# First layer's experts on pairs of samples, with three banks for the first product, gates spread by transfers and other slots for the attention's links

### What is the reference?

```python
# x: (16, 256, 128), W1: (8, 128, 512), W2: (8, 512, 128)
def _L0_ffn_ref(x, Wq, bq, Wk, bk, Wv, bv, Wo, bo, Wg, bg, W1, b1, W2, b2):
    q = x @ Wq + bq
    k = x @ Wk + bk
    v = x @ Wv + bv
    attn = jax.nn.softmax(jnp.einsum('bqh,bkh->bqk', q, k) * scale, axis=-1)
    a = jnp.einsum('bqk,bkh->bqh', attn, v) @ Wo + bo
    x = x + a
    gates = jax.nn.softmax(x @ Wg + bg, axis=-1)
    hmid = jax.nn.relu(jnp.einsum('bsh,ehd->bsed', x, W1) + b1)
    eout = jnp.einsum('bsed,edh->bseh', hmid, W2) + b2
    y = jnp.einsum('bse,bseh->bsh', gates, eout)
    return x + y

h = _layernorm(x, axis=-1) * (1 + cb) + sb
x = x + gb * _L0_ffn_ref(h, ...)
```

### What does the change do?

The experts take two samples at a time: a chunk is one product of 512 columns into one of three banks (1, 4, 5), 32 chunks a pair over two steps of 16 slots. The experts of a pair begin in step 2m+4, where a sample's began in step b+3. ScalarE's two passes, VectorE's subtraction, gating and GpSimd's sums each go over 512 columns; there are half as many. The gates of a sample are transposed once (16 rows), stored to a scratch tensor in HBM and read back with a broadcast into `G_b`, ahead of each expert. The attention's instructions stand in other slots, the scale of the scores moves into the writing of q, and the maximum is negated by the reduction that takes it. The steps of stage B are unrolled where a hardware loop ran the middle ones.

```diff
         def pe_b(pe):
-                    if k % 4 == 0 and chunks_slot(s, k, 4):
...
-                        for e in range(2):
-                            for t in range(NT):
-                                src = gates_b[:, p, t, 2 * q + e:2 * q + e + 1].to_broadcast([128, 128])
-                                ins = nc.tensor.transpose(banks[1][:, e * T + t * 128:e * T + (t + 1) * 128], src, ident)
-                        ins.then_inc(SB["ge_mm"], 1)
-                    if k == 1 and o is not None:
+                    if k == 2 and o is not None:
                         pe.wait_ge(SB["pt"], SB.n("pt", o + 1))
...
-                    if k == 4 and o is not None:
+                    if k == 6 and o is not None:
                         pe.wait_ge(SB["at"], SB.n("at", o + 1))
...
-                    if k == 5 and a is not None:
+                    if k == 6 and a is not None:
                         pe.wait_ge(SB["qk"], SB.n("qk", a + 1))
...
+                    if k == 4 and pair_done(i) is not None:
+                        f = pair_done(i)
+                        pe.wait_ge(SBP["s"], SBP.n("s", f * E0 + E0))
+                        pe.wait_ge(LB["h"], LB.n("h", i))
+                        for c in range(2 * NT):
+                            ins = nc.tensor.transpose(banks[0][:, c * 128:(c + 1) * 128],
+                                                      summed_b[f % 2][:, c * 128:(c + 1) * 128], ident)
+                        ins.then_inc(SBP["fs"], 1)
+                    if k == 9 and o is not None:
+                        pe.wait_ge(SB["xp"], SB.n("xp", o + 1))
...
+                        ins.then_inc(SB["lg_mm"], 1)
+                    if k == 10 and a is not None:
                         pe.wait_ge(SB["xp"], SB.n("xp", a))
...
                         ins.then_inc(SB["v_mm"], 1)
-                    if k == 10 and o is not None:
-                        pe.wait_ge(SB["xp"], SB.n("xp", o + 1))
...
-                    if k == 13 and a is not None:
+                    if k == 14 and o is not None:
+                        pe.wait_ge(SB["gt"], SB.n("gt", o * 3 + 3))
+                        nc.tensor.transpose(banks[0][0:NT * E0, 0:128], gates_b[:, o % 2, :], ident)\
+                            .then_inc(SB["gT_mm"], 1)
+                    if k == 14 and a is not None:
                         pe.wait_ge(SB["p"], SB.n("p", a * NT + NT))
...
-                    if k == 14 and n is not None:
-                        pe.wait_ge(SB["lg"], SB.n("lg", (n - 2) * 3 + 1))
-                        pe.wait_ge(SB["y"], SB.n("y", n - 3))
-                        norm_transpose(pe, LB, 0, n, p0, banks[0])
+                    if k == 15 and n is not None:
+                        if o is not None:
+                            pe.wait_ge(SB["gT"], SB.n("gT", o + 1))
+                        norm_transpose(pe, LB, 0, n, n % 2, banks[0])
+                    m, c = chunk_at(i, k, 0)
+                    if m is not None:
...
+                        pe.wait_ge(SBP["r"], SBP.n("r", m * CHUNKS + c - 2))
+                        w = slice(c * 128, (c + 1) * 128)
+                        product(h_banks[(m * CHUNKS + c) % 3][:, :], w1_hi[:, w], w1_lo[:, w],
+                                xp_hi[:, m % 2, :, :].rearrange("p a n -> p (a n)"),
+                                xp_lo[:, m % 2, :, :].rearrange("p a n -> p (a n)"), True, True)\
+                            .then_inc(SBP["h"], 1)
+                    m, c = chunk_at(i, k, W2_BEHIND)
+                    if m is not None:
...
+                        product(banks[6 + e % 2][:, :], w2_hi[:, w], w2_lo[:, w], hi_b[:, c % 4, :], lo_b[:, c % 4, :],
+                                c % CH == 0, c % CH == CH - 1).then_inc(SBP["w2"], 1)

         def act_b(act):
...
+                    if k == 15 and o is not None:
+                        act.wait_ge(SB["gT_mm"], SB.n("gT_mm", o + 1))
+                        if o >= 2:
+                            act.wait_ge(g_stored[o % 2], o // 2 * 16)
+                        nc.scalar.activation(gT_b[:, o % 2, :], banks[0][0:NT * E0, 0:128], ACT.Copy)\
+                            .then_inc(SB["gT"], 1)
+                    m, c = chunk_at(i, k, 0)
                     if m is not None:
+                        g = m * CHUNKS + c
...
+                        nc.scalar.activation(r_b[:, g % 3, :], h_banks[g % 3][:, :], ACT.Relu, bias=bias)
+                        nc.scalar.activation(hi_b[:, c % 4, :], h_banks[g % 3][:, :], ACT.Relu, bias=bias)\
+                            .then_inc(SBP["r"], 1)

         def dve_b(dve):
+                    m, c = chunk_at(i, k, GATED_BEHIND)
+                    if m is not None and c % CH == CH - 1:
...
+                        dve.wait_ge(g_in[e % 2], (m * E0 + e) // 2 * 32 + 32)
...
-                            nc.vector.tensor_copy(G_b, banks[1][:, :]).then_inc(SB["ge"], 1)
...
+                    if k == 8 and o is not None:
+                        dve.wait_ge(SB["wo"], SB.n("wo", o + 1))
...
+                                                       op0=ALU.add, op1=ALU.add).then_inc(SB["xp"], 1)
+                    if k == 11 and o is not None:
+                        dve.wait_ge(SB["lg_mm"], SB.n("lg_mm", o + 1))
...
+                    if k == 12 and a is not None:
                         dve.wait_ge(SB["v_mm"], SB.n("v_mm", a + 1))
...
-                    if k == 15 and o is not None:
+                    if k == 13 and o is not None:
                         dve.wait_ge(SB["ex2"], SB.n("ex2", o + 1))
...
+                        nc.vector.tensor_tensor(out=gates_b[:, o % 2, :].rearrange("p (e t) -> p t e", t=NT),
...
                                                 op=ALU.mult).then_inc(SB["gt"], 1)

         def sp_b(sp):
+            def load_gates(m, e):
+                for p in range(2):
+                    sp.wait_ge(g_stored[p], (m + 1) * 16)
+                sp.wait_ge(SBP["gd"], SBP.n("gd", m * E0 + e - 1))
+                for p in range(2):
+                    row = gscratch_d[2 * m + p:2 * m + p + 1, e * T:(e + 1) * T].rearrange("a n -> (a n)")
+                    sp.dma_start(G_b[:, e % 2, p * T:(p + 1) * T], row.partition_broadcast(128)).then_inc(g_in[e % 2], 16)
...
-            pipeline(sp, 0, step)
+            for i in range(B + LAG_B):
+                step(i)
```

More of the change, by code:

```diff
@@ L199, in build @@
         yt = sb("yt", [128, 2, NT, D])
-        sT = sb("sT", [128, 2, T])
+        xpT_flat = sb("xpT", [128, 4 * T])
+        summed_flat = sb("summed_b", [128, 4 * T])
+        summed_b = [summed_flat[:, p * 2 * T:(p + 1) * 2 * T] for p in range(2)]
+        G_b = sb("G_b", [128, 2, 2 * T])
+        at_bt = sb("at_b", [128, T])
+        bq_scaled = sb("bq_scaled", [128, 1])[:, :]
         w_a, _, w1_hi_f, w1_lo_f, h2_hi_f, h2_lo_f, hi_flat, lo_flat, xp_hi_flat, xp_lo_flat, w_ab = overlaid(
@@ L655, in build @@
+        h_banks = [banks[k] for k in (1, 4, 5)]
+        SB = signals("qk_mm qk v_mm v s_mm mx ex:2 rc p:2 pt_mm pt av at wo xp xh xl lg_mm lg:3 ex2 gt:3 "
+                     "gT_mm gT")
+        SBP = signals("h:32 r:32 lo:32 w2:32 gd:8 s:8 fs y x", "pair_", batches=PAIRS)
+        g_stored = [sem("g_stored0"), sem("g_stored1")]
+        g_in = [sem("g_in0"), sem("g_in1")]
         LB = norm_signals(0)
         SB.rows = B // 2
-        def chunks_slot(s, k, back):
-            lag, j = (3, k - back) if k >= back else (4, k - back + SLOTS)
-            return (s.b(lag), s.p(lag), j) if s.live(lag) else None
@@ new lines, in sample, with chunk_at, pair_done, step @@
+        def sample(i):
+            return i if 0 <= i < B else None
+        def chunk_at(i, k, behind):
+            g = (i - 4) * SLOTS_S + k - behind
+            return divmod(g, CHUNKS) if 0 <= g < PAIRS * CHUNKS else (None, None)
+        def pair_done(i):
+            return (i - 6) // 2 if i % 2 == 0 and 0 <= i - 6 < B else None
+        def pe_b(pe):
+            def step(i):
+                n, a, o = sample(i), sample(i - 1), sample(i - 2)
+                for k in range(SLOTS_S):
+                    if k == 2 and o is not None:
@@ L706, in step @@
                         ins.then_inc(SB["s_mm"], 1)
[L707 to L712, removed]
+                    if k == 4 and pair_done(i) is not None:
[8 more added lines that the diff above has]
+                        pe.wait_ge(SB["xp"], SB.n("xp", o + 1))
+                        pe.wait_ge(LB["h"], LB.n("h", o + 2))
+                        if i >= 6:
+                            pe.wait_ge(SBP["y"], SBP.n("y", (i - 6) // 2 + 1))
+                        for t in range(NT):
+                            ins = nc.tensor.matmul(banks[0][:, t * E0:(t + 1) * E0],
+                                                   xpT[:, o // 2 % 2, o % 2, t * 128:(t + 1) * 128],
+                                                   col(PACK_B, pb, "wg"), start=True, stop=True)
+                        ins.then_inc(SB["lg_mm"], 1)
```

(184 more changed lines are left out.)

208 lines of the change are left out of this document (40 added, 168 removed).

### Where does the old version spend its time?

How to read it: one execution, slowest core, us unless ns; L and a number is a source line. 1 busy time by engine, 2 the same in 40 slices (tenths; PEclk the granted TensorE clock), 3 DMA queues, 4 the chain that set the end, 5 groups by cost and what they waited for, 6 DMA issues and landing times.

```text
span 1451.2 us, 31457 instructions
## 1 busy us (share of the span) xinstructions
PE 1292.2 (89%) x9376; PEld 1126.8 (78%) x9376; DVE 1059.8 (73%) x3057; ACT 997.2 (69%) x2787; POOL 513.4 (35%) x741
## 2 busy tenths in 40 slices
PE   5999994999999999999967889999966888799997
PEld 3787773899999999999955777887854666588886
DVE  4555555577777777777768889998857888776765
ACT  1222223799999999999936778888864777566665
POOL 1333332153223333232354342222226453144555
PEclk8999996899999999999979999999996999999999
DMA  7000001100000000000000000000001000000001
GB/s 266 3 7 5 4 6 36 80 4 3 3 4 2 2 2 2 4 2 3 3 21 14 15 14 2 1 6 6 8 13 25 16 20 1 1 12 12 22 12 30
DMA packets 23643, 25.21 MB, mean 17 GB/s; under 512 B 2016, under 2 KB 22496, under 8 KB 23152
## 3 DMA queue, kind: packets, MB, share of 16 engines
q1 hardware_dynamic: 23536, 23.91, 5.2%
HBM read 21.70 MB, written 2.20 MB: 16 GB/s over the span
## 4 chain that ended last, share of the span: by engine, by line
PE 28%; DVE 12%; issue 7%; ACT 4%; POOL 1%; DVEq 0%; DMA 0%; POOLq 0%; ACTq 0%
PE bank L263 4%; PE bank L1070 4%; PE bank L264 3%; PE bank L265 3%; PE bank L1439 3%; PE bank L1003 1%; DVE st L290 1%; DVE w_b L1645 1%; DVE xn L327 1%; ACT w_a L1457 1%; PE bank L1015 1%; PE bank L1026 1%; PE bank L335 1%; DVE w_d L1170 1%; PE bank L1080 1%
## 5 line engine op out<-in xcount | busy, mean ns | idle before, releaser
L817 ACT ACTIVATE w_ab<-bank,pb 128x256 f32<-128x256 f32 x512 | 258.9, 506 | 17.5 <-PE bank L265 15.9
L908 DVE TENSOR_TENSOR lo_b<-w_ab,hi_b 128x512 fp32r<-128x512 f32 x256 | 185.4, 724 | 110.7 <-ACT hi_b L818 107.5
L818 ACT ACTIVATE hi_b<-bank,pb 128x256 fp32r<-128x256 f32 x512 | 261.4, 510 | 0.0
L925 POOL TENSOR_TENSOR sT<-sT,w_b 128x256 f32<-128x256 f32 x112 | 103.0, 920 | 259.3 <-DVE w_b L843 259.1
L263 PE MATMUL bank<-xp_hi,w_hi 128*128 128x256 f32 x512 | 167.3, 327 | 6.6 <-ACT hi_b L818 6.0
L311 POOL TENSOR_TENSOR ve<-mv,epsilons 128x2 f32<-128x2 f32 x128 | 34.1, 266 | 322.5 <-DVE mv L294 322.5
L263 PE MATMUL bank<-hi_b,w_hi 128*128 128x256 f32 x512 | 143.2, 280 | 0.3 <-DVE lo_b L908 0.3
L265 PE MATMUL bank<-xp_hi,w_lo 128*128 128x256 f32 x512 | 143.3, 280 | 0.0
L264 PE MATMUL bank<-xp_lo,w_hi 128*128 128x256 f32 x512 | 143.2, 280 | 0.0
L264 PE MATMUL bank<-lo_b,w_hi 128*128 128x256 f32 x512 | 142.9, 279 | 0.0
L265 PE MATMUL bank<-hi_b,w_lo 128*128 128x256 f32 x512 | 142.9, 279 | 0.0
(11 more groups left out here) (245 smaller groups left out, 3788.7 us busy)
## 6 DMA issues: line engine op xcount, KB each, us to landing
pw<-in_pw SPq DMA_DIRECT2D x1, 4096.0 KB, 15.0
gate<-modrow SPq DMA_DIRECT2D x64, 64.0 KB, 2.8
modb<-modrow SPq DMA_DIRECT2D x32, 128.0 KB, 2.9
X<-in_x SPq DMA_DIRECT2D x4, 512.0 KB, 10.8
out<-X SPq DMA_DIRECT2D x8, 256.0 KB, 2.8
pd<-in_pd SPq DMA_DIRECT2D x1, 1993.0 KB, 10.1
pa<-in_pa SPq DMA_DIRECT2D x1, 1921.5 KB, 10.0
pc<-in_pc SPq DMA_DIRECT2D x2, 773.5 KB, 5.1
```

Of the source, the lines that this page charges most:

```text
L817: nc.scalar.activation(r_b[:, k % 2, x], src, ACT.Relu, bias=bias)
L818: ins = nc.scalar.activation(hi_b[:, k % 4, x], src, ACT.Relu, bias=bias)
L908: nc.vector.tensor_tensor(out=lo_b[:, k % 4, :], in0=r_b[:, k % 2, :], in1=hi_b[:, k % 4, :].bitcast(fp32), op=ALU.subtract).then_inc(SB[" ...
L925: nc.gpsimd.tensor_tensor(out=sT[:, p, :], in0=sT[:, p, :], in1=gated_b[:, e % 2, :], op=ALU.add).then_inc(SB["s"], 1)
```

### How fast was the old version?

| | before |
|---|---|
| time, median of 3 runs | 1455.31 us (1455.01 to 1456.6) |
| the profiled execution's own time | 1453.0 us |
| its span | 1451.2 us |
| TensorE busy | 1292.2 us, 89% of the span |
| VectorE busy | 1059.8 us, 73% |
| ScalarE busy | 997.2 us, 69% |
| GpSimd busy | 513.4 us, 35% |
| TensorE share of the chain that ended last | 28% |
| first matmul of the experts starts (timeline) | 264.86 us |
| ScalarE writes `hT` in the filling steps (timeline), starts | 243.40, 255.50, 265.72 us |

### What did the forecast say?

TensorE was taken to bound the experts' stage. From 1455 us, less 38 for gate transposes, plus 10 for filling and 55 for short links, came 1482 us, lowered to a likeliest 1472; range 1432 to 1494 us.

### Did it help?

Change in run time: +3.9%.

| | before | after |
|---|---|---|
| time, median | 1455.95 us | 1513.01 us |
| ratio, 95% interval | | 1.0391 [1.0373, 1.0409] |
| span of the profiled execution | 1451.2 us | 1511.6 us |
| start to the first matmul of the experts | 264.86 us | 280.01 us |
| from there to the start of the last matmul of the experts | 474.00 us | 521.04 us |

The kernel is slower by 57 us. The spans of the two profiled executions differ by 60 us: 47 us of it lie among the experts, 15 us ahead of them (while the first samples fill the pipeline), 1 us behind them, and stages C and D give 3 us back. All starts are read from the timelines.

A forecast was written before the change was run, and what follows sets the result against it.

The forecast's parts named there:

- The wider product buys TensorE almost nothing: Experts' products on TensorE: half as many matmuls at twice the width take the same time, 0.12 against 0.23 us each.
- Removing the gate transposes is worth 38 us: Experts' stage on TensorE: 256 gate transposes at 0.15 us each are lost, 38 us less.
- One more filling step costs 10 us: Start of the experts: they wait for both samples of a pair, one filling step later, about 10 us more.
- Short links cost some 55 us: Experts' steps: links shorter than the engines' lag make TensorE wait some 4 us a step, about 55 over 14 steps.
- The gates, written by VectorE in slot 13 and read in slot 14: VectorE's gates, behind three crowded slots, are wanted by TensorE one slot later: a wait of about 2 us.
- the pair's end, every second step: GpSimd's last sum in slot 3 is wanted in slot 4 of every second step: about 2 us.
- the copy of the gates: ScalarE's copy of the gates in slot 15 is wanted in the same slot: a wait of 0.8 us.
- the logits at 0.5: VectorE's xp in slot 8 is wanted by TensorE in slot 9: a wait of 0.5 us.
- the sum of 1482 us: Whole kernel: 1455 less 38 for transposes, plus 10 for filling and 55 for short links.
- The cut from 1482 to 1472: Whole kernel: likeliest time put at 1472 us, since the waits are the least certain term and may overlap.
- The other way, that with ScalarE relieved the links are met in time: Experts: TensorE stays full, only removed transposes and filling count, 1427 us; chance of faster by over 0.2%: 0.31.

### Why was the prediction wrong?

**The main cause, and what it cost.** The change made the kernel slower because it made some links too short. A link is a value that another engine writes in one slot and that TensorE reads in the same or a later one. The links of the attention, of the norm and of the pair's end (the sum of the experts, written by GpSimd) spanned less time than VectorE, ScalarE and GpSimd lag behind TensorE. With the change TensorE stood among the experts for 62.3 us in waits at four such links, against 8 us in all before. With the links lengthened and nothing else of the change undone, those waits were 1.0 us and the kernel took 1423.41 us, 2.05% (interval 1.7% to 2.4%) less than before the change and 90 us less than with the change as it was. Among the experts alone it is 92 us (429.0 in place of 521.0), of which 61 us are waits; for the other 31 us TensorE was busy longer with the same matmuls (459 us in place of 428), at a granted clock of 0.95 in place of 1.00.

**The wider product buys TensorE almost nothing: right.** Two matmuls of 256 columns stand 0.12 us apart, two of 512 columns 0.23 us, and so the experts' products do after the change, at the full clock.

**Removing the gate transposes is worth 38 us: right in kind, a little small.** With the links lengthened the experts take 429.0 us where they took 474.0: 45 us. The other 7 us are about the time in which TensorE had nothing to do before (8 us of 476).

**One more filling step costs 10 us: it cost half again as much.** The experts of a pair wait for its second sample, so they begin one step later; they start 15.2 us later. One step of the filling took 10.1 us before (from the transposes of the probabilities at 253.86 to those at 263.93 us) and 13.7 us after (265.52 to 279.18 us, from one transpose of the gates to the next).

**Short links cost some 55 us: right link by link, and near in sum.** The gates, written by VectorE in slot 13 and read in slot 14, were put at 2 us and measured 2.4; the pair's end, every second step, at 2 and measured 2.5; the copy of the gates at 0.8 and measured 0.5 in the mean and 0.8 at most; the logits at 0.5 and measured 0.4. The four terms add up to 4.3 us a step, so to 60 us over 14 steps, where the prediction wrote 4 and 55; the waits measured 62.3 us. TensorE's idle time rose by just 55 us, from 8 to 63, since the 8 us before were other waits, which went.

**The step that failed: the sum had no term for the clock, and was then rounded down.** The prediction charged the waits alone and took the matmuls between them at the full clock. But behind some of these waits TensorE's granted clock fell, and its work ran at half speed. Here is the kernel after around a wait for the gates that ends at 443.90 us, in stretches of 2 us (columns: busy us of PE, PEld, DVE, ACT, POOL, then the granted clock, DMA share, GB/s), and the first wide matmuls behind it (start, duration):

```profile
441.00:443.00 2.00, 0.48 (x3) 0.04 (x1) 1.97 (x7) 1.87 (x5) 0.07 (x1) 1.00 0.37 83
443.00:445.00 2.00, 1.10 (x6) 1.10 (x7) 1.90 (x7) 0.66 (x2) 0.00 (x0) 0.78 0.14 27
445.00:447.00 2.00, 2.00 (x6) 1.44 (x5) 0.00 (x0) 0.70 (x2) 0.00 (x0) 0.50 0.00 0
447.00:449.00 2.00, 1.78 (x9) 1.07 (x8) 1.36 (x2) 0.77 (x3) 0.00 (x0) 0.87 0.02 4
```

```profile
444.63 0.78 PE L268 MATMUL bank<-xp_hi,w_hi 128*128 128x512 f32 x1
445.21 0.63 PE L269 MATMUL bank<-xp_lo,w_hi 128*128 128x512 f32 x1
445.63 0.63 PE L270 MATMUL bank<-xp_hi,w_lo 128*128 128x512 f32 x1
```

TensorE is busy for 1.58 of 4 us, then runs at half of its clock (1.2 of 2.4 GHz), and the wide matmuls, once under way, stand 0.42 us apart in place of 0.23. Over the experts the mean granted clock is 0.95; 5% of 522 us is 26 us, as an estimate, since some of that time TensorE stood anyway. With the links left as they were but most of each wait filled with matmuls that nobody reads, the clock was 0.99 and the experts took 18 us less; the kernel took 1502.98 us. TensorE's longer busy time gives 31 us. So some 18 to 31 us are the clock's. The Trainium skill, page "TensorE: Matmul & The Clock Gate", section "HAM oscillation — how this bites in real kernels", tells of a kernel in which each wait for a transfer lets the clock fall, so that the next tile starts at the lower one. The trace agrees in part: the granted clock was 0.50 behind this wait for VectorE, but it stayed at 1.00 through the wait of 2.42 us that ended at 476.17 us.

With 26 us for the clock and 15 us for the filling in place of 10, the prediction's own terms give 1455 - 38 + 15 + 55 + 26 = 1513 us, where 1513.01 was measured; that it fits to the microsecond is luck, since the clock's term is known to some 10 us only. So the clock is the larger part of what the sum of 1482 us lacked, and the filling the smaller. The cut from 1482 to 1472, because the waits "may overlap", went the wrong way: waits did hide one another, but the hidden ones (the probabilities, and the norm as VectorE applies it) had never been in the sum.

**The other way, that with ScalarE relieved the links are met in time: did not happen.** ScalarE was relieved (91% to 69% busy among the experts), and still the four links cost 62.3 us: at the longest of them, the gates, VectorE was busy nearly all the while with what stood ahead of them in its queue (1.90 of the 2 us up to 476.00). The price of this other way, 1427 us, is near what the kernel takes once the links are long enough, 1423.41 us, in part by luck: the experts gave back 45 us, not 38, and began 12.7 us later, not 10.

**What the waits hide.** With only the gates' link lengthened the kernel took 1478.68 us, and a wait of 17.3 us for the probabilities had appeared in the same slot. Moving the pair's end and the logits too gave 1444.94 us. Moving the transposes of the probabilities as well gave 1465.31 us: the wait moved to the norm and grew (25.9 us), and the granted clock among the experts fell from 1.00 to 0.98. That is 20 us slower, of which 12 us lie among the experts, 3 ahead of them, and 6 in stages C and D, which the change leaves alone. Writing the norm four slots earlier then gave 1423.41 us. That last pair of runs is what tells a queue of short links from a round trip, that is, a cycle through ScalarE and VectorE that takes longer than a step: a round trip would not have gone away.

### What carries over to other kernels?

In a software pipeline with in-order engines, give each link the lag of the engine that writes, in slots: here VectorE ended a chunk's subtraction 2.0 us after the chunk's product (469.03 and 467.00 us in the trace after), while a slot of TensorE lasted 1.4 us. By these numbers a link wants two slots or more between writer and reader, and more where the writer's slots are crowded: there, one slot left TensorE 2.4 us short. A change that makes no engine fuller can still lose time if it shortens such links; price TensorE's standing twice, once as the wait and once as the slower clock that may follow it (here 62 us and some 18 to 31 us). And when a wait is taken away, look for the next one in the same slot before judging the fix: one fix of the same kind made this kernel slower (1444.94 to 1465.31 us) until the next was made (1423.41 us).

### What was not expected of the hardware?

A subtraction of 128x16 elements on VectorE (both inputs in SBUF) took 174 to 176 ns before, in all 16 cases; after the change its median was 1071 ns. In one step it ran from 472.30 to 473.37 us, while GpSimd's sum over 512 columns ran from 471.85 to 473.34: it ended when GpSimd did. The subtraction stands on the way to the gates, so by an estimate from these rows about 0.9 us of TensorE's 2.4 us wait for the gates is this; no run took it away alone. The kernel before had its like elsewhere: there the multiplication that writes the gates, also 128x16, had a median of 616 ns, and after the change 175. With the links lengthened the subtraction still had a median of 1071 ns, and TensorE did not wait for the gates: a slow instruction cost nothing there once its link was long enough. The Trainium skill, page "SBUF — State Buffer", section "Who interferes with whom", says that a VectorE instruction with two SBUF inputs contends with a GpSimd instruction that reads SBUF, and that the order of issue decides which of the two is blocked. The trace agrees: GpSimd started first, by 0.45 us, and both ended within 0.03 us.
